# x's tiles 0 to 6 loaded and transposed ahead of f0W, M1 directly behind it, and tiles 4 to 7 finished one at a time

**Profiler page.** How to read it: one execution, slowest core, us unless ns; L and a number is a source line. 1 busy time by engine, 2 the same in 40 slices (tenths; PEclk the granted TensorE clock), 3 DMA queues, 4 the chain that set the end, 5 groups by cost and what they waited for, 6 DMA issues and landing times.

```text
span 68.2 us, 1175 instructions
## 1 busy us (share of the span) xinstructions
PE 63.6 (93%) x407; PEld 56.4 (83%) x407; DVE 42.5 (62%) x177; ACT 29.1 (43%) x64; POOL 4.3 (6%) x17
## 2 busy tenths in 40 slices
PE   3999999999999999999999999999999999999900
PEld 3989999788999998897889999878998896776700
DVE  4204985990489940573779906899588849484510
ACT  0708985990788519496001006103011123673520
POOL 5500001100004600000000000000000000000000
PEclk9999999999999999999999999999999999999997
DMA  0999999999982000000000000000000000346494
GB/s 0 291 364 266 382 315 271 343 429 383 288 183 59 0 0 0 0 10 0 5 0 0 0 0 5 0 0 0 0 0 0 0 10 0 123 185 231 180 356 161
DMA packets 7330, 8.25 MB, mean 121 GB/s; under 512 B 4036, under 2 KB 4296, under 8 KB 7196
## 3 DMA queue, kind: packets, MB, share of 16 engines
q1 hardware_dynamic: 6892, 7.52, 34.4%
q10 hardware_dynamic: 432, 0.66, 2.7%
HBM read 6.07 MB, written 2.10 MB: 120 GB/s over the span
## 4 chain that ended last, share of the span: by engine, by line
PE 76%; DMA 13%; SPq 4%; ACT 1%; issue 1%
PE c L878 16%; DMA f0A_sb<-in_L_ffn_A_dram 13%; PE t L778 8%; PE w L788 6%; PE w L796 5%; PE w L792 5%; PE w L980 5%; PE c L904 3%; PE c L841 3%; PE c L888 3%; PE c L796 3%; PE c L792 3%; PE c L788 3%; PE c L915 3%; PE c L778 3%; PE w L904 3%
## 5 line engine op out<-in xcount | busy, mean ns | idle before, releaser
L878 PE MATMUL c<-Q,xT 128*128 128x204 f32 x64 | 11.9, 337 | 0.0
L878 PEld LDWEIGHTS c<-Q,xT 128*128 128x128 f32 x64 | 10.9, 190 | 0.1
L350 ACT ACTIVATE expd<-shifted 128x32 f32<-128x32 f32 (+2 forms) x8 | 1.8, 219 | 11.7 <-DVE shifted L629 8.7
L649 DVE SCALAR_TENSOR_TENSOR gated<-picked,inv,c 128x128 f32<-128x128 f32 x16 | 4.6, 344 | 0.1
L824 PE MATMUL w<-gatedT 128*128 128x128 f32 x12 | 2.9, 434 | 1.1 <-DVE gatedT L690 1.1
L662 DVE SCALAR_TENSOR_TENSOR xT<-c,bcol,xT 128x512 f32<-128x512 f32 x4 | 2.9, 747 | 1.5 <-PE c L796 1.5
L382 ACT CAST gatedT_hi<-t 128x512 fp32r<-128x512 f32 x2 | 1.2, 586 | 5.9 <-PE t L778 5.9
L980 PE MATMUL w<-ppT,c1W_sb 128*128 128x68 f32 x32 | 3.7, 273 | 0.0
L662 DVE SCALAR_TENSOR_TENSOR xT<-w,bcol,xT 128x512 f32<-128x512 f32 x4 | 3.0, 749 | 1.1 <-PE w L796 1.1
L980 PEld LDWEIGHTS w<-ppT,c1W_sb 128*128 128x128 f32 x32 | 3.7, 192 | 0.0
L394 ACT COPY gatedT<-t 128x256 f32<-128x256 f32 (+1 forms) x3 | 1.3, 445 | 5.4 <-PE t L778 5.4
(11 more groups left out here) (178 smaller groups left out, 154.2 us busy)
## 6 DMA issues: line engine op xcount, KB each, us to landing
out_dram<-x_sb SPq DMA_DIRECT2D x7, 256.0 KB, 2.1
f0W_sb<-in_L_ffn_W_base_dram SPq DMA_DIRECT2D x1, 1024.0 KB, 7.4
x_sb<-in_x_dram SPq DMA_DIRECT2D x1, 1024.0 KB, 7.7
c1W_sb<-in_L_cond_W_dram SPq DMA_DIRECT2D x1, 1024.0 KB, 11.4
x_sb<-in_x_dram ACTq DMA_DIRECT2D x2, 256.0 KB, 3.9
x_sb<-in_x_dram SPq DMA_DIRECT2D x2, 256.0 KB, 4.4
c0B_sb<-in_L_cond_B_dram SPq DMA_DIRECT2D x1, 256.0 KB, 3.2
c0A_sb<-in_L_cond_A_dram SPq DMA_DIRECT2D x1, 256.0 KB, 8.3
```

What stands on the lines that cost most here:

```text
L649: last = nc.vector.scalar_tensor_tensor(out=gated[:, tiles[k], :].rearrange("p (e r) -> p e r", r=R), in0=pk[:, k, :].unsqueeze(2).to_broa ...
L878: last = nc.tensor.matmul(cbank[i // TPB][:, o:o + NQ], xT[:, c, i * P:(i + 1) * P], Q[:, c, :], start=(c == 0 and i % TPB == 0), stop=(c ...
```

**Timings so far.**

- time, median of 3 runs (lowest to highest): 69.98 us (69.9 to 70.26)
- profiled execution: its own time: 70.0 us
- its span in the profile: 68.2 us
- TensorE matmul / weight load busy: 63.6 us (93%) / 56.4 us (83%)
- VectorE / ScalarE / GpSimd busy: 42.5 / 29.1 / 4.3 us
- share of the chain that ended last: TensorE / DMA / sync queue / ScalarE: 76% / 13% / 4% / 1%
- DMA, mean over the span: 121 GB/s, 8.25 MB

**Reference program.**

```python
def layer0(x):
    h   = x @ B[id].T ; c = h @ A[id].T           # one of 8 adapters, rank 16, by batch row: (c0B, c0A)
    base = c @ W_base.T + b_base                       # f0W, f0b
    probs = softmax(c @ W_router.T); top 2, renormed   # f0Wr
    return base + 2 * sum_e gate_e * (c @ A_e.T) @ B_e.T   # 8 experts, rank 16: f0A, f0B
def layer1(x):
    logits = x @ Wr.T + 5 * onehot(id); gates = softmax of the top 2      # c1Wr
    y = x @ W.T + 2 * sum_e gate_e * (x @ A_e.T) @ B_e.T                  # c1W, c1A, c1B
    g = softmax of the top 2 of y @ Wr1.T                                 # 4 experts: f1Wr
    return sum_e g_e * (y @ A1_e.T) @ B1_e.T                              # f1A, f1B
x = x + layer0(x); x = x + layer1(x)
```

**Change tried.** Every x tile gets a load and a semaphore of its own; x0 is split over both queues, x3 and x5 go to the scalar queue, x2, x4 and x6 to the sync queue, f0W is loaded in two halves, one on each queue, and x7 goes behind c0A. TensorE transposes x4, x5 and x6 ahead of f0W, makes M1 right behind f0W's transposes, then transposes x7 and makes the second half's h0, and both calls of log0, ahead of the c1W products. f0B and c1A are transposed before log0. c0A's high part is written by GpSimd in place of ScalarE. The warm-up reads a constant of ones and has 7 matmuls in place of 6. At the end tiles 4 and 5 use stacked halves as 6 and 7 do; each tile's product is finished before the next tile's transposes back, ScalarE copies tile 5 and VectorE tile 6.

```diff
@@ -59,16 +59,16 @@
-    FILLS = [["c0B", "x3", "small", "x5", "a0", "b0", "b1", "b2", "m6"],
-             ["x0", "f0A", "x4", "f1B", "a1", "m0", "m1", "m7"],
-             ["x1", "fW0", "rows"], ["x2", "fW1"], ["fW2", "x6", "c1A"], ["fW3", "x7", "f0B"]]
+    FILLS = [["x0", "x5", "x7", "f0B", "a0", "b0", "b1", "b2", "m6"],
+             ["c0B", "x6", "f0A", "c1A", "f1B", "a1", "m0", "m1", "m7"],
+             ["x1", "fW0", "small"], ["x2", "fW1", "rows"], ["x3", "fW2"], ["x4", "fW3"]]
...
-    SPLITS = ["c0B", "x0", "x1", "x2", "x3", "fW0", "c0A", "fW1", "fW2", "fW3", "H0", "M1", "x4", "x5", "x6", "x7", "f0B", "a0", "H1", "f1B", "a1", "m0",
-              "m1", "m6", "m7"]
+    SPLITS = ["x0", "c0B", "x1", "x2", "x3", "x4", "x5", "fW0", "fW1", "fW2", "fW3", "x6", "H0", "M1", "x7", "f0B", "a0", "H1", "f1B", "a1",
+              "m0", "m1", "m6", "m7"]
...
@@ -276,30 +279,32 @@
         def _(sp):
+            sp.dma_start(x_sb[:, 0, 0:D // 2], x_tok[:, 0, 0:D // 2]).then_inc(ld["x0"], 16)
             sp.dma_start(c0B_sb[:, :], er_rows(c0B)).then_inc(ld["c0B"], 16)
             sp.dma_start(x_sb[:, 2, :], x_tok[:, 2, :]).then_inc(ld["x2"], 16)
-            sp.dma_start(x_sb[:, 3, :], x_tok[:, 3, :]).then_inc(ld["x3"], 16)
+            sp.dma_start(x_sb[:, 4, :], x_tok[:, 4, :]).then_inc(ld["x4"], 16)
             sp.dma_start(ids_i[:, 0:NB], ids0.rearrange("(a b) -> a b", a=1).to_broadcast([BPT, NB])).then_inc(ld["ids"], 16)
...
                          allow_slow_non_contiguous=True).then_inc(ld["ids"], 16)
-            sp.dma_start(f0W_sb[:, :, :], f0W.rearrange("(k p) d -> p k d", p=P)).then_inc(ld["f0W"], 16)
+            sp.dma_start(x_sb[:, 6, :], x_tok[:, 6, :]).then_inc(ld["x6"], 16)
+            sp.dma_start(f0W_sb[:, TPB:C, :], f0W_k[:, TPB:C, :]).then_inc(ld["f0W"], 16)
             sp.dma_start(c0A_sb[:, :, :, :].rearrange("p e j r -> p e (j r)"), four_rows(c0A)).then_inc(ld["c0A"], 16)
+            sp.dma_start(x_sb[:, 7, :], x_tok[:, 7, :]).then_inc(ld["x7"], 16)
             sp.dma_start(f0A_sb[:, :], er_rows(f0A)).then_inc(ld["f0A"], 16)
...
             sp.dma_start(rows_sb[B_AT:NR, 0:P], f0b.rearrange("(c p) -> c p", p=P)).then_inc(ld["rows"], 16)
-            sp.dma_start(x_sb[:, HALF:TILES, :], x_tok[:, HALF:TILES, :]).then_inc(ld["xh1"], 16)
-            sp.dma_start(c1W_sb[:, :, :], c1W.rearrange("(p j) d -> p j d", j=C)).then_inc(ld["c1W"], 16)
             sp.dma_start(f0B_sb[:, :, :, :].rearrange("p e j r -> p e (j r)"), four_rows(f0B)).then_inc(ld["f0B"], 16)
             sp.dma_start(c1A_sb[:, :], er_rows(c1A)).then_inc(ld["c1A"], 16)
+            sp.dma_start(c1W_sb[:, :, :], c1W.rearrange("(p j) d -> p j d", j=C)).then_inc(ld["c1W"], 16)
             sp.dma_start(c1B_sb[:, :, :, :].rearrange("p e j r -> p e (j r)"), four_rows(c1B)).then_inc(ld["c1B"], 16)
...
             for i in range(TILES - 1):
-                if i == 5:
-                    sp.wait_ge(tile5_out, 1)
+                if i == 6:
+                    sp.wait_ge(tile6_out, 1)
                 else:
...
@@ -330,6 +335,8 @@
+            pool.wait_ge(ld["c0A"], 16)
+            nc.gpsimd.tensor_copy(c0A_split[0][:, :, :, :], c0A_sb[:, :, :, :].rearrange("p e j r -> p j e r")).then_inc(c0A_hi_made, 1)
             repack("c0A", c0A_sb, c0A_er[:, :, :, :])
...
@@ -338,8 +345,11 @@
         def _(act):
-            act.dma_start(x_sb[:, 0, :], x_tok[:, 0, :]).then_inc(ld["x0"], 16)
+            act.dma_start(x_sb[:, 0, D // 2:D], x_tok[:, 0, D // 2:D]).then_inc(ld["x0"], 16)
             act.dma_start(x_sb[:, 1, :], x_tok[:, 1, :]).then_inc(ld["x1"], 16)
+            act.dma_start(x_sb[:, 3, :], x_tok[:, 3, :]).then_inc(ld["x3"], 16)
+            act.dma_start(x_sb[:, 5, :], x_tok[:, 5, :]).then_inc(ld["x5"], 16)
+            act.dma_start(f0W_sb[:, 0:TPB, :], f0W_k[:, 0:TPB, :]).then_inc(ld["f0W"], 16)
...
@@ -397,18 +407,26 @@
+            x_tile(0)
             t = take("c0B")
             nc.scalar.copy(c0BT[0][:, :, :], cols(t, ER)).then_inc(hi_ready, 1)
-            for i in range(HALF):
+            for i in range(1, HALF):
                 x_tile(i)
-            for i in range(HALF):
+            x_full(0)
+            x_full(1)
+            x_tile(4)
+            x_tile(5)
+            for i in range(2, 5):
                 x_full(i)
-            f0W_chunk(0)
-            act.wait_ge(ld["c0A"], 16)
-            nc.scalar.copy(c0A_split[0][:, :, :, :], c0A_sb[:, :, :, :].rearrange("p e j r -> p j e r")).then_inc(hi_ready, 1)
-            for j in range(1, C):
+            for j in range(C):
                 f0W_chunk(j)
+            x_tile(6)
+            x_full(5)
+            x_full(6)
             H_half(0)
+            act.wait_ge(m1_wide_done, 1)
+            nc.scalar.copy(M1[0][:, :], wide[1][:, :]).then_inc(hi_ready, 1)
+            x_tile(7)
             t = take("f0A")
...
@@ -417,29 +435,20 @@
             free("rows", nc.scalar.copy(Q[:, :, ER:ER + E], t[:, :, C1WR_AT:C1WR_AT + E]))
-            act.wait_ge(m1_wide_done, 1)
-            nc.scalar.copy(M1[0][:, :], wide[1][:, :]).then_inc(hi_ready, 1)
+            x_full(7)
             act.wait_ge(m1_narrow_done, 1)
-            nc.scalar.copy(M1_narrow[:, :], cbank[3][:, 0:N0]).then_inc(narrow_ready, 1)
-            x_tile(4)
-            x_tile(5)
-            x_full(4)
-            x_tile(6)
-            x_tile(7)
-            exps(E, HALVES[0])
-            x_full(5)
-            x_full(6)
-            x_full(7)
+            nc.scalar.copy(M1_narrow[:, :], cbank[2][:, 0:N0]).then_inc(narrow_ready, 1)
...
             nc.scalar.copy(f0BT[0][:, :], BT_full[:, :]).then_inc(hi_ready, 1)
+            t = take("c1A")
+            free("c1A", nc.scalar.copy(Q[:, :, 0:ER], cols(t, ER)))
+            exps(E, HALVES[0])
             act.wait_ge(qp_done, 1)
...
             nc.scalar.activation(c1BP[:, :], wide[1][:, bp_at:bp_at + NPP], ACT.Copy, scale=L1_SCALE).then_inc(qp_ready, 1)
-            t = take("c1A")
-            free("c1A", nc.scalar.copy(Q[:, :, 0:ER], cols(t, ER)))
             gated_T("a0", HALVES[0])
...
@@ -464,14 +473,14 @@
             emit(1)
-            mixed_T("m1", GROUPS[1])
+            stacked_T("m1", GROUPS[1])
             exps(E4, GROUPS[2])
...
             emit(3)
-            stacked_T("m6", 6)
             emit(4)
-            stacked_T("m7", 7)
-            emit(6)
+            stacked_T("m6", [6])
+            stacked_T("m7", [7])
+            emit(5)
             act.wait_ge(y_done, 9)
...
@@ -715,19 +724,23 @@
             dve.wait_ge(setup_step, 7)
+            x_tile(4)
+            x_tile(5)
             H_half(0)
             f0W_low(0)
-            low("c0A", c0A_split[1][:, :, :, :], c0A_sb[:, :, :, :].rearrange("p e j r -> p j e r"), c0A_split[0][:, :, :, :])
+            dve.wait_ge(c0A_hi_made, 1)
+            nc.vector.tensor_tensor(c0A_split[1][:, :, :, :], c0A_sb[:, :, :, :].rearrange("p e j r -> p j e r"),
+                                    c0A_split[0][:, :, :, :].bitcast(F32), ALU.subtract).then_inc(c0A_lo_made, 1)
             for j in range(1, C):
                 f0W_low(j)
+            x_tile(6)
             H_low(0)
             low("M1", M1[1][:, :], wide[1][:, :], M1[0][:, :])
-            x_tile(4)
-            x_tile(5)
+            x_tile(7)
+            H_half(1)
             dve.wait_ge(consts_made, 4)
-            interleave(gate0(0), x_tiles(6, 7))
+            interleave(gate0(0))
             low("f0B", f0BT[1][:, :], BT_full[:, :], f0BT[0][:, :])
-            H_half(1)
             gated_low("a0", HALVES[0])
...
@@ -742,12 +755,12 @@
             run(last2, 3)
-            mixed_low("m1", GROUPS[1])
+            stacked_low("m1", GROUPS[1])
             interleave(last2)
-            dve.wait_ge(y_done, 6)
-            nc.vector.tensor_copy(out_sb[:, 5, :], y_bank(5)[:, :]).then_inc(tile5_out, 1)
-            stacked_low("m6", 6)
-            stacked_low("m7", 7)
+            stacked_low("m6", [6])
+            stacked_low("m7", [7])
+            dve.wait_ge(y_done, 7)
+            nc.vector.tensor_copy(out_sb[:, 6, :], y_bank(6)[:, :]).then_inc(tile6_out, 1)
...
@@ -818,10 +833,12 @@
+            ones = nc.const_aps.tensor(1.0, (P, P), F32)
+
             def warm(n):
...
                 for _ in range(n):
-                    nc.tensor.matmul(wide[1][:, 0:P], gatedT1[:, 0:P], gatedT1[:, 0:P], start=True, stop=True)
+                    nc.tensor.matmul(wide[1][:, 0:P], ones, ones, start=True, stop=True)
...
@@ -917,33 +931,48 @@
-            def y_stacked(i):
-
-
-                pe.wait_ge(lo_ready, split_count(f"m{i}"))
+            def y_stacked(name, i):
+
+
+                pe.wait_ge(lo_ready, split_count(name))
                 pe.wait_ge(upper_ready, 1)
...
                     w = slice(at, at + n)
-                    nc.tensor.matmul(b, stackedT[:, stacked(i)], f1BT[0][:, w], start=False, stop=False, skip_group_check=True)
```

(109 more changed lines are left out.)

**After the run.** New time over old: 1.0319, so slower.

| | before | after |
|---|---|---|
| time, median (lowest to highest) | 70.12 us (69.9 to 70.6, 4 runs) | 73.41 us (72.29 to 76.34, 4 runs) |
| ratio to before | | 1.0319, 95% interval 1.0251 to 1.0387 |
| profiled execution: own time, span | 70.0 us, 68.2 us | 72.29 us, 70.5 us |
| TensorE matmul busy | 63.6 us | 65.1 us |
| TensorE's first products (h0) start | 7.33 us | 9.15 us |

The median after the change holds two executions, 74.22 and 76.34 us, with a mean granted clock of 0.973 and 0.951, and the ratio and all that follows use the other two, 72.29 and 72.59 us (1.0 and 0.995), whose mean is 72.44 us. The change costs 2.3 us.

The account below looks back on a forecast made before the run. The prediction took TensorE to bound the kernel, with 76% of the chain of waits. Its sum was 69.98 + 0.5 (f0W) - 0.3 (end) - 0.1 (start) = 70.1 us, range 69.4 to 71.0 us.

Parts of the forecast that it names:

- only three places can move the end: Whole kernel: only f0W's load (+0.5 us), the end (-0.3 us) and the start (-0.1 us) change the time.
- f0W, 0.5 us of waiting: Early load: f0W lands at about 11.7 us, TensorE reaches it at about 11.5 us; estimate 0.5 us of new waiting.
- later landing, 12.6 us: f0W with the same by-catch of later loads lands at nearly 12.6 us; with c0A behind, 1.1 us waiting, about 70.9 us.
- The end, 0.3 us off: Last store, tile 7's left half: no longer behind tile 6's store, it starts near 65.03 us, so 0.3 us comes off.
- four products at 0.23 us with six in 0.89 us: TensorE's products at the end: four of 0.23 us cost the same as six in 0.89 us.
- The start, 0.1 us off: Start: warm-up no longer waits until 1.05 us, first useful transposes take twice the later 0.11 us; 0.1 us off.
- c0A's high part on GpSimd in time: Before M1: GpSimd writes c0A's high part in time for M1; a like copy there took 0.61 us.

Follow-up runs that it names:

- the execution traced of a third: Changed kernel with the spreading of the ids on TensorE behind tiles 4 and 5, VectorE's copy behind tiles 1 to 3's low parts: 71.55 us; this execution 74.39 us.
- the kernel with the light scalar queue: Changed kernel with x5 and the first half of f0W moved from the scalar queue to the sync queue behind the ids: 71.6 us, ratio 1.0200.

**Why the prediction was wrong.**

The prediction was 70.1 us with a range up to 71.0 us. The kernel took 72.29 and 72.59 us in the executions that are compared, 3.2% over the kernel before. The main cause is the order and the queues of the first loads (c0B, x0 to x3 and the ids), not their sum: x2 and the ids landed 1.8 to 1.9 us later than before (7.2 for 5.3 us, 8.6 for 6.8 us), TensorE stood for 0.55 us and 0.65 us between 6.6 and 8.9 us, and its first products began at 9.15 us in place of 7.33 us. With the first loads and their queues put back as they were, and the rest of the change kept, the kernel took 70.97 us: 1.5 of 2.3 us. The delay is not made up later, as f0W had landed (11.8 us) before TensorE reached it (13.39 us). The kernel before could absorb some: with only its end changed, one execution began its first products at 7.91 us in place of 7.33 us, was 0.3 us late at f0A's transposes (12.77 us for 12.50 us), whose load landed at 12.5 us in both, and 0.1 us late at c1W.

**The step that failed: only three places can move the end, with the loads counted at f0W alone.** The prediction summed the bytes up to f0W and never asked when the small and early loads in front of it would land; a wait for them was put at nothing, and it was 1.2 us. They had little slack: before the change x3 landed at about 6.4 us and its transposes began at 6.71 us, and VectorE copied the ids at 6.80 us, 0.3 us before TensorE spread them at 7.14 us. Two things took more than that.
- What stands on the other queue counts. With x5 and half of f0W on the scalar queue behind x1, the ids behind x2 and x3 on the sync queue reached VectorE at 8.16 us and the kernel took 71.82 us; with the same two loads on the sync queue behind the ids, 6.57 us and 70.97 us. From the changed kernel the same move took off 0.8 us. The Trainium skill, "DMA: Bandwidth & Descriptors", section "Queues, rings and completion order", has each DMA engine take turns between the queues with work for it, a packet at a time. The runs agree for x3 (5.6 us from issue to landing for 4.6 us) and the ids, and not for x2, which landed 4.1 us after issue either way.
- The order of the first loads counts, 0.6 us with either filling of the scalar queue. As second load of the sync queue x2 landed 4.1 to 4.3 us after issue in five kernels, in one of them with a third load of the same size on the scalar queue at the same time; as third, behind half of x0 and c0B, it took 5.5 us in two kernels, whether the scalar queue held three loads or five, and 6.4 us in the execution traced of a third. That x2's place is the cause is not shown by itself, as x0's split, x3's queue and the place of the ids changed with it. Why the step is as large as 1.4 us is open too: at 6 to 7 us of the kernel with the light scalar queue the DMA moved only 199 GB/s, and no run takes that apart.

**f0W, 0.5 us of waiting.** The landing came out, the wait did not. f0W was forecast for 11.7 us and landed at 11.8 us, in part by luck: by then 3.4 MB had moved and not 3.15 MB, with the DMA faster than forecast (363 and 325 GB/s for 319 and 278 GB/s). TensorE, late already, reached it at 13.39 us. Only with the first loads put back does the term show, as 0.3 us (11.75 us where 11.44 us was possible). The prediction's later landing, 12.6 us, is also a wrong sum: the 0.79 MB then missing take 2.8 us at its 278 GB/s, which gives 13.0 us, and even that would not have reached the measured time.

**The end, 0.3 us off.** Wrong: the end alone, put into the kernel before, took 69.99 us against 70.17 us, a ratio of 0.998 with 1 inside its interval (0.9952 to 1.0013). The interval alone would just allow 0.3 us off; the trace decides, with the last store at 65.39 us for 65.32 us. The prediction saw that the last store would no longer queue behind tile 6's store, and that is so. It held TensorE's end fixed, though, and that came 0.36 us later (65.13 for 64.77 us). 0.1 us of that is from far ahead of the end. The equation of four products at 0.23 us with six in 0.89 us did hold: with the transposes back between them, tiles 4 and 5 took 1.85 us for 1.92 us. What was missed is that their stacked form has one transpose more (0.1 us), and above all that tile 7's transposes back (0.35 us) no longer fill the wait for tile 6's low half but stand behind tile 6's product, which starts only 0.1 us earlier for it.

**The start, 0.1 us off.** About right: the useful transposes began at 3.89 us in place of 4.03 us. It was lost in the next wait.

**c0A's high part on GpSimd in time.** Right: GpSimd wrote it at 13.03 us in 0.61 us, and M1 began at 15.23 us.

**What the prediction did not speak of: gate a0.** Its transposes stood ahead of f1B's transposes and of the second log0 call, 1.3 us of work that covered ScalarE's and VectorE's split of the result (0.59 us and 0.69 us). The change takes this cover away. With its place put back beside the first loads the kernel took 70.45 us in place of 70.97 us, and x1T took 5.69 us in place of 6.18 us, so this is 0.5 us. The 0.4 us that then remain over the kernel before (ratio 1.0051, 1.0020 to 1.0082) were not taken apart. The trace of that kernel shows small losses that could make such a sum: its first products begin 0.3 us later (7.62 for 7.33 us), M1's first pass, four products, takes 1.28 us for 1.01 us, and TensorE waits 0.25 us in front of f0A's transposes, by the view for ScalarE's copy of an x tile.

**What to carry to other kernels.**

When loads are moved, list every consumer in order with the landing of its load and its slack, from the smallest load on; a sum of bytes up to the largest load says nothing on those in front of it. Bulk on a second queue delays a small load that unlocks an engine; to put such a load ahead of the bulk on its own queue is the obvious thing to try, which no run here did. And a transpose whose result is split on two other engines wants about their time of other work behind it; moving work "to where it is ready" takes such covers away.

**What the runs showed of the hardware.**

- A second queue gives hardly more bandwidth here. With the first loads as before, 2.99 MB moved from 1.0 to 10.2 us with x5 and half of f0W on the sync queue, and 3.09 MB with them on the scalar queue, by the GB/s of its stretches; the DMA engines' share between 5.7 and 10.2 us was 1.03 and 1.04. The Trainium skill, "DMA: Bandwidth & Descriptors", section "Issuing engines are not separate DMA queues", says that DMAs started by different engines run on the same 16 DMA engines and interleave.
- TensorE's first transposes take twice the later time, for a time that differs from run to run, while the record shows the granted clock as 1.00 (full, 2.4 GHz) throughout. Four took 0.88 us until 5.7 us in the kernel before and still about 0.9 us at 5.65 us in the changed one; with the first loads put back, c0B's took 0.46 us at 3.99 us. There it bought nothing, as TensorE then waited 0.63 us for x1.
- A longer gap in the same place was followed by the lower clock. In the execution in which x2 landed 6.4 us after issue, TensorE did nothing from 5.93 to 8.05 us; the granted clock, 1.00 until 8 us, was 0.72 from 8 to 9 us, 0.50 (1.2 GHz) from 9 to 11 us and 0.57 from 11 to 12 us, then 1.00 again. Four products of 128x256 took 1.00 us from start to start at 9.80 us, where they took 0.56 us at the full clock.
